# Scores and shifted products on four row groups at once, and two heads to one 32-column tile of value results

**Profiler page.** How to read it: one execution, slowest core, us unless ns; L and a number is a source line. 1 busy time by engine, 2 the same in 40 slices (tenths; PEclk the granted TensorE clock), 3 DMA queues, 4 the chain that set the end, 5 groups by cost and what they waited for, 6 DMA issues and landing times.

```text
span 232.1 us, 5028 instructions
## 1 busy us (share of the span) xinstructions
PE 223.3 (96%) x1825; PEld 186.4 (80%) x1825; DVE 166.9 (72%) x433; ACT 120.6 (52%) x288; POOL 70.0 (30%) x105
## 2 busy tenths in 40 slices
PE   8999998899899999999999999999999999989994
PEld 8878887798886788988898889877688887766783
DVE  1677757898977795546555657988788788598862
ACT  2575948697853553223322334165655656757642
POOL 5624599124410305844042910342000000220200
PEclk9999999999999999999999999999999999999999
DMA  6970001000000002202202072000000000000003
GB/s 158 241 195 5 1 3 47 3 0 0 3 0 3 0 6 64 71 0 68 63 5 68 25 201 71 1 3 0 0 3 3 3 0 3 0 3 1 0 0 90
DMA packets 11868, 8.18 MB, mean 35 GB/s; under 512 B 3012, under 2 KB 11144, under 8 KB 11848
## 3 DMA queue, kind: packets, MB, share of 16 engines
q1 hardware_dynamic: 11848, 7.91, 12.7%
HBM read 5.81 MB, written 0.52 MB: 27 GB/s over the span
## 4 chain that ended last, share of the span: by engine, by line
PE 82%; ACT 8%; DVE 7%; issue 1%; POOL 0%; DVEq 0%; ACTq 0%; POOLq 0%
PE ps L676 12%; PE ps L478 9%; PE ps L850 9%; PE ps L480 9%; PE ps L479 9%; ACT probs L984 7%; PE ps L795 4%; PE ps L767 4%; PE ps L754 3%; PE ps L474 3%; PE ps L566 3%; PE ps L485 2%; PE ps L555 2%; PE ps L469 2%; DVE probs L1309 2%; PE ps L544 2%
## 5 line engine op out<-in xcount | busy, mean ns | idle before, releaser
L1041 ACT ACTIVATE kT<-ps 128x512 f32<-128x512 f32 x32 | 19.1, 598 | 47.2 <-PE ps L480 47.2
L676 PEld LDWEIGHTS ps<-w,kT 128*128 128x128 f32 x256 | 30.9, 192 | 1.2
L676 PE MATMUL ps<-w,kT 128*128 128x128 f32 x256 | 31.0, 275 | 0.0
L1385 DVE TENSOR_TENSOR kT<-ps,kT 128x512 f32<-128x512 f32 x32 | 21.8, 688 | 11.1 <-PE ps L480 8.8
L1392 DVE SCALAR_TENSOR_TENSOR x_sb<-ps,comb,x_sb 128x128 f32<-128x128 f32 x64 | 18.0, 342 | 13.5 <-PE ps L676 13.5
L478 PE MATMUL ps<-xT_hi,w_hi 128*128 128x512 f32 x64 | 26.7, 417 | 0.2 <-DVE kT L1385 0.2
L480 PE MATMUL ps<-xT_hi,w_lo 128*128 128x512 f32 x64 | 25.2, 393 | 0.0
L479 PE MATMUL ps<-xT_lo,w_hi 128*128 128x512 f32 x64 | 25.0, 390 | 0.0
L984 ACT ACTIVATE probs<-ps,negmax 128x128 f32<-128x128 f32 x64 | 22.6, 412 | 1.8 <-DVE negmax L1297 1.8
L1479 DVE TENSOR_REDUCE probs<-ps 128x8 f32<-128x1024 f32 x16 | 19.4, 1223 | 4.3 <-PE ps L754 4.3
L415 POOL TENSOR_TENSOR w_hi<-w_raw,zero 128x512 fp32r<-128x512 f32 x8 | 9.3, 1166 | 43.1 <-DMA w_raw<-in_L_ffn_W 28.4
(11 more groups left out here) (208 smaller groups left out, 511.1 us busy)
## 6 DMA issues: line engine op xcount, KB each, us to landing
w_raw<-in_L_ffn_W SPq DMA_DIRECT2D x16, 128.0 KB, 2.2
k_st<-h_a SPq DMA_DIRECT2D x12, 128.0 KB, 2.6
w<-in_L_ffn_W SPq DMA_DIRECT2D x8, 128.0 KB, 2.2
x_sb<-in_x SPq DMA_DIRECT2D x2, 256.0 KB, 5.1
ctx_sb<-in_ctx SPq DMA_DIRECT2D x2, 192.0 KB, 3.4
w_raw<-in_L_xattn_Wq SPq DMA_DIRECT2D x1, 256.0 KB, 5.1
wo<-in_L_xattn_Wo SPq DMA_DIRECT2D x1, 256.0 KB, 5.1
k_i<-in_L_ffn_k SPq DMA_DIRECT2D x1, 256.0 KB, 3.4
```

What stands on the lines that cost most here:

```text
L676: ins = pe.matmul(ps[:, 4 + slot, k * C:(k + 1) * C], uT[:, slot, c, k * P:(k + 1) * P], w3[:, buf, c, :], start=(c == 0), stop=(c == NH - 1))
L1041: act.activation(silu[:, c, :], ps[:, c, :], ACT.Silu).then_inc(b_silu, 1)
L1385: dve.tensor_tensor(uT[:, slot, c, :], ps[:, 2 + c, :], silu[:, c, :], ALU.mult).then_inc(b_u, 1)
```

**Timings so far.**

- median of 3 runs: 234.13 us (233.51 to 234.72)
- profiled execution, its own time: 234.19 us
- its span in the profile: 232.1 us
- granted TensorE clock: 1.00

**Task.**

```python
def _L1_xattn_ref(x, context, Wq, bq, Wk, bk, Wv, bv, Wo, bo):   # 16 heads, D_HEAD = 8
    q = split_heads(x @ Wq + bq)
    k = split_heads(context @ Wk + bk)
    v = split_heads(context @ Wv + bv)
    scores = jnp.einsum('bhqd,bhkd->bhqk', q, k) * scale
    attn = jax.nn.softmax(scores, axis=-1)
    out = jnp.einsum('bhqk,bhkd->bhqd', attn, v)
    out = out.transpose(0, 2, 1, 3).reshape(B, S, D_EMBED)
    return out @ Wo + bo
...
x = x + _L0_xattn_ref(_layernorm(x), ctx_768, ...)
x = x + _L0_ffn_ref(_layernorm(x), ...)
x = x + _L1_xattn_ref(_layernorm(x), ctx_768, ...)
x = x + _L1_ffn_ref(_layernorm(x), ...)
```

**Modification.** Two things are done. First, the scores of half a now use row groups 2(1 - a) and 2(1 - a) + 1, and for steps 2 to 5 (and the second half of step 1) the 8 shifted products of a half and the 8 score products of sequence s + 2 are issued alternately, one of each, in one function `c_both`, which waits for everything that either of them needs. Second, the value results of two heads lie in one 32-column tile: each head has its 8 values and its column of ones in its own 16 of the 32 columns, the rest is zero, and the second head's product is added to the first's in PSUM. The result of a half then takes 128 columns instead of 256, the copy out of PSUM is 128x256 instead of 128x512, and 2 transposes take the place of 4. The rows of the output weights are loaded in an order that fits, in two DMAs.

```diff
-        ov = sb("ov", [P, NG * P])
+        ov = sb("ov", [P, 2 * P])
...
+
+        def score_row(a, r):
+
+            return 2 * (1 - a) + r
...
+            wo1_in = A["L1_xattn_Wo"].rearrange("(g a n) c -> a g n c", g=NG, a=2)
             for dst, src in ((wq1[:, :], A["L1_xattn_Wq"]), (wk1[0:CK, :], A["L1_xattn_Wk"]),
...
-                             (wo1[:, :], A["L1_xattn_Wo"]), (bo1[:, :], row(A["L1_xattn_bo"], P))):
+                             (wo1[0:C // 2, :], wo1_in[0]), (wo1[C // 2:C, :], wo1_in[1]), (bo1[:, :], row(A["L1_xattn_bo"], P))):
...
@@ -440,9 +445,15 @@
 
             pool.memset(top_w, 0.0).then_inc(zeros_ok, 1)
             chain(pool.memset(qo[:, :, :, :], 0.0))
-            chain(pool.memset(v_a[:, :, :, D1:D1 + 1], 1.0))
             pool.wait_ge(v1_ok, NT)
-            pool.tensor_copy(v_a[:, :, :, 0:D1], v1.rearrange("p b (h d) -> p b h d", d=D1)).then_inc(c_v, 1)
+            v_two = v_a.rearrange("p b (n r) w -> p b n r w", r=2)
+            v_one = v1.rearrange("p b (n r d) -> p b n r d", r=2, d=D1)
+            for r in range(2):
+                at = r * VW // 2
+                chain(pool.memset(v_two[:, :, :, r, at + D1:at + D1 + 1], 1.0))
+            for r in range(2):
+                at = r * VW // 2
+                pool.tensor_copy(v_two[:, :, :, r, at:at + D1], v_one[:, :, :, r, :]).then_inc(c_v, 1)
...
+            def c_score(b, a, g, r):
+                row = score_row(a, r)
+                rows, bs = slice(32 * row, 32 * row + 32), slice(b * P, (b + 1) * P)
+                return pe.matmul(ps[:, s_bank(b, a) + r, g * P:(g + 1) * P], q_all[rows, g, bs], k_st[rows, g, bs],
+                                 start=True, stop=True, tile_position=(32 * row, 0))
+
+            def c_shift_one(b, a, g, r):
+                row = 2 * a + r
+                rows = slice(32 * row, 32 * row + 32)
+                return pe.matmul(ps[:, E_BANK + r, g * P:(g + 1) * P], k_st[rows, g, b * P:(b + 1) * P],
+                                 q_sh[rows, b % 2, g * P:(g + 1) * P], start=True, stop=True, tile_position=(32 * row, 0))
+
             def c_scores(b, a):
 
-                if a == 0 and b == 4:
-                    pe.wait_ge(c_q, NG * NT)
                 if b > 0:
                     pe.wait_ge(c_max, 1 if (b, a) == (1, 0) else 2 * b + a)
                 for g in range(NG):
                     if b == 0 and a == 0 and g != 1:
                         pe.wait_ge(c_q, max(g + 1, 2))
-                    for r in (2 * a, 2 * a + 1):
-                        rows, bs = slice(32 * r, 32 * r + 32), slice(b * P, (b + 1) * P)
-                        ins = pe.matmul(ps[:, s_bank(b, a) + r % 2, g * P:(g + 1) * P], q_all[rows, g, bs], k_st[rows, g, bs],
-                                        start=True, stop=True, tile_position=(32 * r, 0))
+                    for r in range(2):
+                        ins = c_score(b, a, g, r)
                 ins.then_inc(c_s, 1)
 
...
                 for g in range(NG):
-                    for r in (2 * a, 2 * a + 1):
-                        rows = slice(32 * r, 32 * r + 32)
-                        ins = pe.matmul(ps[:, E_BANK + r % 2, g * P:(g + 1) * P], k_st[rows, g, b * P:(b + 1) * P],
-                                        q_sh[rows, b % 2, g * P:(g + 1) * P], start=True, stop=True,
-                                        tile_position=(32 * r, 0))
+                    for r in range(2):
+                        ins = c_shift_one(b, a, g, r)
                 ins.then_inc(c_st, 1)
+
+            def c_both(b, a):
+
+                if a == 0:
+                    pe.wait_ge(c_qa, b + 1)
+                if a == 0 and b == 2:
+                    pe.wait_ge(c_q, NG * NT)
+                pe.wait_ge(c_exp, 2 * b + a)
+                pe.wait_ge(c_max, 2 * (b + 2) + a)
+                for g in range(NG):
+                    for r in range(2):
+                        shifted = c_shift_one(b, a, g, r)
+                        scores = c_score(b + 2, a, g, r)
+                shifted.then_inc(c_st, 1)
+                scores.then_inc(c_s, 1)
...
                 for r in range(2):
                     for g in range(NG):
-                        ins = pe.matmul(ps[VW * g:VW * (g + 1), M0 + b % 2, (2 * a + r) * P:(2 * a + r + 1) * P],
-                                        v_a[:, b, 4 * g + 2 * a + r, :], p1T[:, a, r, g, :], start=True, stop=True)
+                        ins = pe.matmul(ps[VW * g:VW * (g + 1), M0 + b % 2, a * P:(a + 1) * P],
+                                        v_a[:, b, 4 * g + 2 * a + r, :], p1T[:, a, r, g, :], start=(r == 0), stop=(r == 1))
                 ins.then_inc(c_o, 1)
...
-                    for r in range(4):
-                        ins = pe.transpose(ps[:, bank, r * P:(r + 1) * P], ov[:, r * P:(r + 1) * P], ident[:, :])
+                    for a in range(2):
+                        ins = pe.transpose(ps[:, bank, a * P:(a + 1) * P], ov[:, a * P:(a + 1) * P], ident[:, :])
                     ins.then_inc(c_ovT, 1)
...
             def c_step(s):
-                if s < NB:
+                if s < 2 or s + 2 == NB or s + 1 == NB:
                     c_shifted(s, 0)
+                elif s + 2 < NB:
+                    c_both(s, 0)
...
                 if s == 1:
                     c_queries(NG + 2)
-                if s + 2 < NB:
                     c_scores(s + 2, 0)
-                if s == 1:
                     c_queries(NG + 3)
                 if s + 1 < NB:
                     c_turn_max(s + 1)
...
-                if s < NB:
+                if s + 2 < NB:
+                    c_both(s, 1)
+                elif s < NB:
                     c_shifted(s, 1)
-                if s + 2 < NB:
-                    c_scores(s + 2, 1)
                 if s < NB:
                     c_values(s, 0)
...
-                    act.activation(ov[:, :], ps[:, M0 + b % 2, :], ACT.Copy).then_inc(c_ov, 1)
+                    act.activation(ov[:, :], ps[:, M0 + b % 2, 0:2 * P], ACT.Copy).then_inc(c_ov, 1)
...
-                top = top_w[:, b % 2, :, :].rearrange("p g (r m) -> p r g m", r=4)[:, 2 * a:2 * a + 2, :, NS - 1]
+                top = top_w[:, b % 2, :, :].rearrange("p g (r m) -> p r g m", r=4)[:, score_row(a, 0):score_row(a, 0) + 2, :, NS - 1]
...
-                o = ps[:, t_bank(b), :].rearrange("p (r g d) -> p r g d", r=4, d=VW)
-                rsum = rsum1[:, :].rearrange("p (r g) -> p r g", r=4)
-                dve.reciprocal(rsum, o[:, :, :, D1]).then_inc(c_rs, 1)
+                o = ps[:, t_bank(b), 0:2 * P].rearrange("p (h d) -> p h d", d=VW // 2)
+                dve.reciprocal(rsum1[:, :], o[:, :, D1]).then_inc(c_rs, 1)
```

More of the change, by code:

```diff
@@ L385, in _ @@
             pool.wait_ge(ln_xn, 4)
-            pool.wait_ge(ld_w1, 16 * 8)
+            pool.wait_ge(ld_w1, 16 * 9)
             pool.wait_ge(split_w0, 3)
@@ L599, in a_step @@
                     pe.wait_ge(const_ok, 4)
-                    pe.wait_ge(ld_w1, 16 * 8)
+                    pe.wait_ge(ld_w1, 16 * 9)
                     for t in range(NT):
@@ L787, in c_values @@
                     if b == 0:
-                        pe.wait_ge(c_v, 1)
+                        pe.wait_ge(c_v, 2)
                     elif b == 1:
@@ L1281, in stack_bias @@
                 dve.wait_ge(masks, 10)
-                dve.wait_ge(ld_w1, 16 * 8)
+                dve.wait_ge(ld_w1, 16 * 9)
                 dve.tensor_scalar(bq1_r[:, :], bq1[:, :], sign[0:2, 2:3], None, ALU.mult).then_inc(masks, 1)
@@ L1496, in c_normalise @@
                     dve.wait_ge(c_oT_ps, b)
-                dve.tensor_tensor(o1[:, :].rearrange("p (g r d) -> p r g d", r=4, d=D1), o[:, :, :, 0:D1],
-                                  rsum.unsqueeze(3).to_broadcast([P, 4, NG, D1]), ALU.mult).then_inc(c_norm, 1)
+                dve.tensor_tensor(o1[:, :].rearrange("p (h d) -> p h d", d=D1), o[:, :, 0:D1],
+                                  rsum1[:, :].unsqueeze(2).to_broadcast([P, H1, D1]), ALU.mult).then_inc(c_norm, 1)
             def c_residual(b):
```

**Forecast.** TensorE bounds the middle steps before the change, VectorE after it. Gains of 2.3 us (steps 2 to 5), 0.3 us (step 1) and 0.7 us (steps 6 to 8), less 0.3 us, net 3.0 us: 231.1 us, range 229.9 to 232.7 us.

**Outcome.** The edit saved 0.85% of the run time.

The changed kernel takes 231.91 us (median of 5 executions, 231.69 to 232.08) against 234.13 us before (233.51 to 234.72): a ratio of 0.9915, with a 95% interval of 0.9896 to 0.9933 (the two medians alone give 0.9905). It is about 0.9% faster, inside the range that was given.

The account below looks back on a forecast made before the run.

Parts of the forecast that it names:

- That four row groups work side by side: Middle steps: 16 matmuls on four row groups take 0.61 us against 1.04 us, so each `c_both` saves TensorE about 0.43 us.
- That TensorE falls below VectorE, which becomes the bound,: Middle steps: TensorE's work falls to about 3.55 us, below VectorE's 4.01 us, and VectorE becomes the bound.
- The middle step was forecast at 4.15 us: Middle of the changed stage: a step goes from 4.72 us to 4.15 us, 0.57 us less.
- the wait ahead of the second maximum: Middle step, VectorE: some 0.1 us of waiting, since the second maximum needs `c_both` after the first.
- the 2.6 us forecast: Steps 2 to 5 give 4 x 0.57 = 2.3 us; step 1, partly joined, gives 0.3 us.
- The loss at the start: Before steps 0 and 1: reversed groups collide where the trace showed an accidental overlap, giving back 0.3 us.
- The shorter way of the value results: Steps 6 to 8: shorter transposes and copy save about 0.3 us each, of which 0.7 us is counted.
- The strongest way to the other side: Scores, maximum, next joint products form a serial loop; 0.4 us more per pass keeps steps at 4.7-4.8 us, kernel 234.4 us.

**Why the prediction was right, and what it mis-sized.**

The prediction was 231.1 us with a range of 229.9 to 232.7 us; the kernel took 231.91 us after 234.13 us before. The direction and the mechanism held, and three terms of the sum were too favourable: a gain of 3.0 us was forecast, and the traces give the change 1.94 us. Another 0.23 us of the measured difference lie ahead of the first maximum and are not its work; without them the time would still be inside the range. (A step of this stage works on one sequence in two halves. In each half TensorE makes 8 score products, VectorE takes their maxima and adds them to the queries, and TensorE makes 8 shifted products from these for the exponential.) The main cause of the gain: in the middle steps of the second attention TensorE set the pace at 4.73 us a step, and with scores and shifted products on four different row groups and two transposes fewer its work falls to 3.81 us, so that VectorE, with its wait for the joint products, sets the pace at 4.25 us. With the two sets kept on the same two row groups and everything else of the change in place, the kernel took 234.88 us in the execution that kept its clock, and the step was 5.05 us at full clock. With the row groups alone, and the value results laid out as before, it took 232.09 us.

- **That four row groups work side by side** was right. It was read from one place in the trace before, where 16 products took 0.61 us. In the changed kernel the maximum on VectorE, which reads the scores, starts 0.74 us after the first of 16 products, with only two groups 1.16 us. The Trainium skill's page "TensorE: Matmul & The Clock Gate" (section "Measured speedup vs the span model") gives 3.07 times for four row tiles against one at 512 columns. No run here shows that comparison; twice the groups shortened the way from the first product to the maximum 1.6 times (1.16 / 0.74) at 128 columns.
- **That TensorE falls below VectorE, which becomes the bound,** was right. A VectorE addition that costs 0.11 us lengthened the step of the changed kernel from 4.25 to 4.37 us and left that of the kernel before as it was (4.74 us after 4.73 us). With 0.23 to 0.34 us of TensorE work given back by the old layout of the value results, the two steps took 4.26 and 4.37 us. TensorE's work was forecast at 3.55 us and is 3.81 us, mostly because 16 joint products keep it busy for 0.67 us and not 0.61 us and the transposes save less than was put; this cost nothing, since TensorE no longer sets the pace. The Trainium skill's page "TensorEngine Tiling (Array Packing)" (section "PSUM Bottleneck") warns that tiling speeds up TensorE but not the reading of PSUM, which may become the bottleneck. The trace agrees: the two maxima, VectorE reading 128x1024 from PSUM in 1.22 us each, are more than half of the step.
- **The middle step was forecast at 4.15 us and is 4.25 us.** The step that failed is the wait ahead of the second maximum, put at 0.1 us. It is 0.29 us, because these products may start only when the first maximum has freed its PSUM banks: 0.14 us to the first product and 0.74 us to the second maximum make 0.88 us, and the addition of the maxima to the queries on VectorE hides some 0.6 us of them. Part of the miss was made good by chance: VectorE is busy for 3.89 us of the step and not for the 4.01 us that were taken from the kernel before, in the main because the first maximum no longer waits and starts 0.08 us before the instruction ahead of it ends. Over steps 1 to 5 the gain is 2.09 us in place of the 2.6 us forecast.
- **The loss at the start was put at 0.3 us and is 0.50 us.** Before the change, the second half's scores (row groups 2 and 3) overlapped by accident with the first half's shifted products (groups 0 and 1) of steps 0 and 1. With the groups reversed both are on groups 0 and 1, and in step 1 they start 0.49 us apart instead of 0.02 us. From the first maximum to the first maximum of sequence 3 it takes 12.95 us in the kernel before, 12.95 with the new value layout alone, 12.97 us with the joint order on unreversed groups, but 13.43 to 13.46 us in all kernels with reversed groups.
- **The shorter way of the value results was put at 0.7 us for the last steps, which gained 0.35 us.** Part of it is a price that was read wrongly: two transposes fewer shorten the chain by 0.22 us (0.59 to 0.37 us) and not by 0.30. Where the rest of the difference lies was not followed. With this part alone the kernel took 232.60 us, the step was 4.52 us, all of it TensorE's, and the last steps gained 0.37 us.
- **The strongest way to the other side,** a serial loop of joint products and maxima, was a real limit but not a costly one. Two times (1.24 + 0.14 + 0.74) is 4.24 us, just what VectorE's own chain takes. When each half took 0.41 us more, with only two row groups, this loop did set the step at 5.05 us, and the kernel was not shown to be faster than before (234.88 us).

Where the rest of the gain went: in the middle steps the two parts save the same thing. Counted from the first maximum to the last addition, the row groups alone gain 1.52 us, the value layout alone 1.14 us and both 1.94 us, because once TensorE is below VectorE the second saving falls mostly into idle time: the middle steps gain 0.77 us by the value layout alone, 1.95 us by the row groups alone and 2.09 us by both. And the joint waits cost something: with reversed groups but each set of products behind its own waits only, the kernel took 231.19 us, 0.7 us less than the change as it was made, with a step of 4.12 us.

**What to carry to other kernels.**

When one engine is busy for a whole step, a saving on it is worth only the distance to the next engine: add up that engine's work in the same step, its waits in the loop included, and expect later savings on the first engine to fall into idle time. Give two sets of small products that follow each other different row groups, and leave each set its own waits, because here TensorE overlapped them in whatever order they were issued. Look also for overlaps that the kernel has by accident, in the start-up steps above all, since a new assignment of row groups can take them away.

**What the runs showed of the hardware that was not expected.**

TensorE starts products of free row groups ahead of products that were issued earlier. With the 8 shifted products issued as a block ahead of the 8 scores, the first scores started at 178.60 us and the last shifted products, issued ahead of them, at 178.87 us. The Trainium skill's page "TensorE: Matmul & The Clock Gate" says in its section "The mechanism" that weight loads for a row group that doesn't conflict are pulled ahead of matmuls in flight. The trace agrees, with the score weights loaded from 178.60 us, while the last shifted products were still to start. The same section says, where it lists what overlaps, that matmuls start and end strictly in program order; the recorded starts here differ from that across row groups, and the measurement decides for the starts.

The TensorE clock can fall in this stage. With the joint order on only two row groups three of four executions had a mean granted TensorE clock of 0.911 to 0.922. One of them was traced: the clock fell from 1.00 (2.4 GHz) to 0.50 (1.2 GHz) at about 178 us and came back at about 216 us, and it took 249.34 us where the execution at full clock took 234.88 us. Busy time, in the last stretch at full clock, in that in which it fell, and in the one behind it:

```profile
170.99:176.04 5.05, 4.41 (x75) 3.45 (x73) 3.50 (x6) 2.60 (x5) 0.00 (x0) 1.00 0.00 0
176.04:178.81 2.77, 2.52 (x37) 2.04 (x36) 2.17 (x5) 1.05 (x2) 0.00 (x0) 0.87 0.00 0
178.81:186.98 8.17, 8.17 (x74) 6.55 (x75) 4.09 (x7) 2.58 (x5) 0.00 (x0) 0.50 0.01 2
```

TensorE had been busy for 4.41 of 5.05 us before. The changed kernel is busy for 3.33 of 4.22 us in the same place and for 3.81 of 4.25 us afterwards and keeps 0.997 or more in all its executions, and the kernel with only the new value layout, whose TensorE is busy for 4.52 of 4.52 us, had the clock fall in one of ten executions (251.37 us at a mean granted clock of 0.909, against 232.60 us). The kernel before is busy for the whole step too, and its mean granted clock is 0.997 or more in all the executions of it that were taken beside the experiments. So these busy times alone don't explain the fall, and why it came in one kernel and not in another was not settled.
